# Selecting the tail of the candidates in one piece, counting with a tiny addend, and another order of a tile's steps

## The edit

- GpSimd writes the pairs of the last rectangle (8 of the 50 candidates, which can't be among the first eight) a second time, straight into `rem1`, so that VectorE's first replacement in `take` handles 42 columns instead of 50. GpSimd also makes `first` before `cand`, with a semaphore of its own.
- TensorE adds 3 x 2^-100 to the count of neighbours, in a matmul of one column per tile. With that VectorE takes the reciprocal of the count straight from PSUM, and the maximum with 1 is dropped.
- In the last tile VectorE takes all 8 heads in one call, and forms `drop` of the tile before itself; GpSimd did that until now.
- TensorE does the high products of score groups 0 and 1 before the low products of group 0. It adds the bias of `combine` last, runs `descend` before `ascend`, and turns x2 after 20 aggregation columns, not 18. At the end it keeps warm with 16 and 1 multiplications instead of 22.
- ScalarE does `mean` ahead of the first `keep_sim`, `squares_of` ahead of the second half of `mask_inv`, and `normalise` ahead of `keep_up`. GpSimd sums `e16` ahead of `mean_of`.

```diff
@@ -52,6 +52,8 @@
 assert SLOTS == [i * TOPK + j for i in range(TOPK) for j in range(TOPK) if (i + 1) * (j + 1) <= TOPK]
 FIRST_RECTS = [(0, 1, 8), (1, 1, 4), (2, 2, 2), (4, 4, 1)]
 FIRST = sum(ni * nj for _, ni, nj in FIRST_RECTS)
+HEAD = S - RECTS[-1][1] * RECTS[-1][2]
+assert all((s // TOPK + 1) * (s % TOPK + 1) > 8 for s in SLOTS[HEAD:])
 assert FIRST == sum((i + 1) * (j + 1) <= 8 for i in range(TOPK) for j in range(TOPK))
 
 
@@ -397,16 +400,21 @@
             def pairs(t, b):
 
                 pool.wait_ge(ranked, 4 * t + 4)
-                for table, rects in ((cand, RECTS), (first, FIRST_RECTS)):
+                tables = ((first[:, b], FIRST_RECTS, first_ready), (cand[:, b], RECTS, None),
+                          (rem1[:, :, HEAD:], RECTS[-1:], cand_ready))
+                for table, rects, ready in tables:
+                    if ready is cand_ready:
+                        at_least(pool, top_ready, t)
                     slot = 0
                     for i0, ni, nj in rects:
-                        o = table[:, b, :, slot:slot + ni * nj].rearrange("p h (i j) -> p h i j", j=nj)
+                        o = table[:, :, slot:slot + ni * nj].rearrange("p h (i j) -> p h i j", j=nj)
                         sx = s16[:, b, 0, :, i0:i0 + ni].rearrange("p h (i o) -> p h i o", o=1)
                         sy = s16[:, b, 1, :, 0:nj].rearrange("p h (o j) -> p h o j", o=1)
                         last = pool.tensor_tensor(o, sx.to_broadcast([P, HEADS, ni, nj]),
                                                   sy.to_broadcast([P, HEADS, ni, nj]), ALU.add)
                         slot += ni * nj
-                last.then_inc(cand_ready, 1)
+                    if ready:
+                        last.then_inc(ready, 1)
 
             def fall(t, b):
 
@@ -871,11 +881,7 @@
 
             def count_neighbours(t, b):
                 dve.wait_ge(agg_done, t + 1)
-                dve.tensor_scalar(deg1[:, b:b + 1], agg_ps[b][:, D:D + 1], 1.0, None, ALU.max).then_inc(deg_step, 1)
-
-            def one_over_count(t, b):
-                dve.wait_ge(deg_step, t + 1)
-                dve.reciprocal(rdeg[:, b:b + 1], deg1[:, b:b + 1]).then_inc(rdeg_ready, 1)
+                dve.reciprocal(rdeg[:, b:b + 1], agg_ps[b][:, D:D + 1]).then_inc(rdeg_ready, 1)
 
             count = [0, 0]
 
@@ -910,21 +916,24 @@
                 if others[2]:
                     others[2]()
 
-            def take(t, b, sb_, h0, *others):
-
-                hs = range(h0, h0 + 4)
-                best = top if t < T - 1 else last_top
-                if h0 == 0:
-                    dve.wait_ge(cand_ready, t + 1)
-                    at_least(dve, drop_ready, t)
+            def take(t, b, sb_, hs, best, *others):
+
+                if hs[0] == 0:
+                    dve.wait_ge(first_ready, t + 1)
+                    if best is top:
+                        at_least(dve, drop_ready, t)
                 n = {h: signal(dve.max(best[:, h, 0:8], first[:, b, h]), sb_) for h in hs}
                 if others:
                     others[0]()
+                if hs[0] == 0:
+                    dve.wait_ge(cand_ready, t + 1)
                 for h in hs:
+                    if h == 4 and others:
+                        others[1]()
                     dve.wait_ge(steps[sb_], n[h])
-                    n[h] = signal(dve.match_replace(rem1[:, h], best[:, h, 0:8], cand[:, b, h], TAKEN), sb_)
+                    n[h] = signal(dve.match_replace(rem1[:, h, 0:HEAD], best[:, h, 0:8], cand[:, b, h, 0:HEAD], TAKEN), sb_)
                 if others:
-                    others[1]()
+                    others[2]()
                 for h in hs:
                     dve.wait_ge(steps[sb_], n[h])
                     n[h] = signal(dve.max(best[:, h, 8:16], rem1[:, h]), sb_)
@@ -935,7 +944,7 @@
                     last = dve.match_replace(rem2[:, h], best[:, h, 8:16], rem1[:, h], TAKEN)
                     if h < HEADS - 1:
                         signal(last, sb_)
-                if h0 + 4 == HEADS:
+                if hs[-1] == HEADS - 1:
                     last.then_inc(top_ready, 1)
 
             def sum_top(t):
@@ -947,6 +956,13 @@
                 at_least(dve, pool_step, 5 * t - 3)
                 dve.wait_ge(z_step, t + 1)
                 dve.reciprocal(zrec[:], zsum[:]).then_inc(zrec_ready, 1)
+
+            def fall_top(t):
+
+                dve.wait_ge(e16_ready, t)
+                dve.wait_ge(top_ready, t + 1)
+                dve.tensor_tensor(drop[:], top[:], top[:, :, 0:1].to_broadcast([P, HEADS, TOPK]),
+                                  ALU.subtract).then_inc(drop_ready, 1)
 
             def last_tile():
 
@@ -1006,28 +1022,26 @@
                     rank(i + 1, 1 - b, b, 0, clear_other)
                     rank(i + 1, 1 - b, b, 1)
                 if i == T - 1:
-                    take(i, b, b, 0)
-                    sum_top(i - 1)
-                    one_over_sum(i - 1)
-                    take(i, b, b, 4)
+                    take(i, b, b, range(HEADS), last_top, lambda: fall_top(i - 1),
+                         lambda: sum_top(i - 1), lambda: one_over_sum(i - 1))
                     last_tile()
                     return
                 if i == T:
                     return
                 if live(0):
-                    take(i, b, b, 0)
+                    take(i, b, b, range(0, 4), top)
                 if live(1) and live(-1):
                     rank(i + 1, 1 - b, b, 2, lambda: one_over_sum(i - 1))
                 elif live(1):
                     rank(i + 1, 1 - b, b, 2)
                 if i == T - 2:
                     rank(i + 1, 1 - b, b, 3)
-                    take(i, b, b, 4)
+                    take(i, b, b, range(4, HEADS), top)
                     return
                 if live(0):
-                    take(i, b, b, 4)
+                    take(i, b, b, range(4, HEADS), top)
                 if live(3):
-                    rank(i + 1, 1 - b, b, 3, lambda: count_neighbours(i + 3, 1 - b), lambda: one_over_count(i + 3, 1 - b))
+                    rank(i + 1, 1 - b, b, 3, lambda: count_neighbours(i + 3, 1 - b))
                 elif live(1):
                     rank(i + 1, 1 - b, b, 3)
 
@@ -1172,6 +1187,8 @@
                     pe.wait_ge(mask_rest, t)
                     at_least(pe, aggn_ready, t - 1)
                 for c in range(c0, c1):
+                    if c == 1:
+                        pe.matmul(agg_ps[b][:, D:D + 1], up_rows[:], tiny[:], start=False, stop=False)
                     if c > 0:
                         pe.matmul(agg_ps[b][:, 0:D], mask[:, b, c], lo[:, c], start=False, stop=False)
                     mm = pe.matmul(agg_ps[b][:, 0:D + 1], mask[:, b, c], hi[:, c, 0:D + 1], start=(c == 0),
@@ -1198,10 +1215,9 @@
             def combine(t):
                 pe.wait_ge(lhs_ready, t + 1)
                 at_least(pe, r1_ready, t)
-                pe.matmul(ob_ps, up_rows[:], cbias[:], start=True, stop=False)
                 for q in range(4):
-                    mm = pe.matmul(ob_ps, lhs4[:, q], wab[:, q], start=False, stop=(q == 3))
-                mm.then_inc(ob_done, 1)
+                    pe.matmul(ob_ps, lhs4[:, q], wab[:, q], start=(q == 0), stop=False)
+                pe.matmul(ob_ps, up_rows[:], cbias[:], start=False, stop=True).then_inc(ob_done, 1)
 
             def turn_x2(t):
                 pe.wait_ge(x2_ready, t + 1)
@@ -1210,24 +1226,29 @@
                     mm = pe.transpose(tp2_ps[:, k * P:(k + 1) * P], x2[:, k * P:(k + 1) * P], ident[:])
                 mm.then_inc(tp2_done, 1)
 
-            def similar(t, gs=range(4)):
+            def similar(t, gs=range(4), parts=(0, 1)):
 
                 for g in gs:
-                    if t == 0 and g > 0:
-                        pe.wait_ge(lo_split, g + 2)
-                    at_least(pe, sim_ready, 4 * t + g - 1)
-                    if g == 0:
-                        pe.wait_ge(x2hi_ready, t + 1)
-                    products = [(k, x2t_hi, rhs) for k in range(KD) for rhs in (wsim_hi, wsim_lo)]
-                    products += [(k, x2t_lo, wsim_hi) for k in range(KD)]
-                    for n, (k, lhs, rhs) in enumerate(products):
-                        if t == 0 and g == 0 and lhs is x2t_hi:
-                            pe.wait_ge(hi_split if rhs is wsim_hi else lo_split, k + 1)
-                        if g == 0 and n == 2 * KD:
+                    bank = sim_ps[g % 2][:].rearrange("p a k -> p (a k)")
+                    cols = slice(g * 512, (g + 1) * 512)
+                    if 0 in parts:
+                        if t == 0 and g > 0:
+                            pe.wait_ge(lo_split, g + 2)
+                        at_least(pe, sim_ready, 4 * t + g - 1)
+                        if g == 0:
+                            pe.wait_ge(x2hi_ready, t + 1)
+                        for k in range(KD):
+                            for rhs in (wsim_hi, wsim_lo):
```

(68 more changed lines are left out.)

## What the kernel has to compute

```python
mask = (adj > 0).astype(x.dtype)
deg = jnp.sum(mask, axis=1, keepdims=True)
agg = mask @ x / jnp.maximum(deg, 1.0)
combined = jnp.concatenate([x @ W_self + b_self, agg @ W_nb + b_nb], axis=-1)
x1 = x0 + relu(combined @ W_comb + b_comb)          # x is layernorm(x0)
...
q = (x @ W_q).reshape(b, n, 2, 8, 128).transpose(2, 0, 1, 3, 4)   # x is layernorm(x1)
sim = jnp.einsum('pbnhd,hkpd->pbnhk', q, keys)      # 16 rows of 128 scores a node
sx, ix = top_k(sim[0], 16)
sy, iy = top_k(sim[1], 16)
all_scores = (sx[..., :, None] + sy[..., None, :]).reshape(b, n, 8, 256)
scores, pk_idx = top_k(all_scores, 16)
h = gelu(jnp.einsum('bnd,bnhkd->bnhk', x, down_embed[pk_idx]))
h = softmax(scores) * h
return x1 + jnp.einsum('bnhk,bnhkd->bnd', h, up_embed[pk_idx])
```

## The kernel as it stood

| | |
|---|---|
| median of 3 runs | 453.81 us (452.12 to 454.34) |
| the profiled execution | 452.8 us, its span 451.0 us |
| VectorE busy | 428.0 us (95%) |
| TensorE busy | 420.4 us (93%) |
| ScalarE busy | 354.3 us (79%) |
| GpSimd busy | 336.0 us (75%) |
| share of the chain that ended last | DVE 80%, PE 11%, issue 3% |
| 230 to 245 us, busy of 15.00 | PE 15.00, DVE 15.00, ACT 13.37, POOL 12.34, granted clock 1.00 |
| 425 to 440 us, busy of 15.00 | PE 6.34, DVE 13.98, ACT 8.06, POOL 10.62, granted clock 0.78 |

### Profiler output for the unedited kernel

The page is one execution under the profiler, slowest core; times in us unless marked ns, Lnnn a source line. Parts: engine busy times, 40 slices in busy tenths (PEclk is TensorE's granted clock), DMA queues, the critical chain, the costliest instruction groups (busy, mean ns, idle before and its releaser), DMA issues.

```text
span 451.0 us, 11117 instructions
## 1 busy us (share of the span) xinstructions
PE 420.4 (93%) x2703; PEld 292.9 (65%) x2703; DVE 428.0 (95%) x3090; ACT 354.3 (79%) x634; POOL 336.0 (75%) x822
## 2 busy tenths in 40 slices
PE   1799999999999999999999999999999999996836
PEld 1578657766776677667766776677667766773325
DVE  5785979999999999999999999999999999999995
ACT  3865548898889888988898889888988899846451
POOL 4646174777977897789778977797789777877773
PEclk9999999999999999999999999999999999999778
DMA  8996423354235423552355235522552260000001
GB/s 286 389 423 221 171 89 127 139 177 160 73 143 188 170 70 138 187 170 79 129 188 184 76 116 188 188 83 107 187 188 90 99 211 26 25 1 12 12 12 36
DMA packets 21071, 62.68 MB, mean 139 GB/s; under 512 B 2395, under 2 KB 16526, under 8 KB 17806
## 3 DMA queue, kind: packets, MB, share of 16 engines
q1 hardware_dynamic: 21006, 61.98, 39.5%
HBM read 55.42 MB, written 3.41 MB: 130 GB/s over the span
## 4 chain that ended last, share of the span: by engine, by line
DVE 80%; PE 11%; issue 3%; SPq 2%; DMA 2%; POOL 1%; ACT 1%; DVEq 0%; ACTq 0%
DVE rest L901 23%; DVE s L896 17%; DVE s L906 16%; DVE rem L925 8%; DVE rem L935 8%; DVE top L930 4%; DVE top L920 3%; PE agg_ps L1253 2%; DMA raw<-in_adj_t 2%; PE sim_ps L1119 2%; PE sim_ps L1228 1%; PE agg_ps L1177 1%; PE agg_ps L1176 1%; PE agg_ps L1137 1%; PE agg_ps L1130 1%
## 5 line engine op out<-in xcount | busy, mean ns | idle before, releaser
L1177 PE MATMUL agg_ps<-hi,mask 128*128 128x257 f16 x650 | 146.7, 273 | 0.0
L1176 PE MATMUL agg_ps<-lo,mask 128*128 128x256 f16 x625 | 139.8, 273 | 0.0
L901 DVE MATCH_REPLACE8 rest<-s,sim_sb 128x128 f32<-128x128 f32 x416 | 120.5, 378 | 0.0
L896 DVE MAX8 s<-sim_sb 128x8 f32<-128x128 f32 x416 | 99.5, 376 | 1.1 <-ACT sim_sb L666 1.0
L906 DVE MAX8 s<-rest 128x8 f32<-128x128 f32 x416 | 100.4, 383 | 0.0
L666 ACT ACTIVATE sim_sb<-sim_ps,wsim_scale 128x512 f32<-128x512 f32 x104 | 71.0, 682 | 24.4 <-PE sim_ps L1228 23.8
L1228 PE MATMUL sim_ps<-wsim_hi,x2t_hi 128*128 128x512 f16 x208 | 80.1, 385 | 0.6 <-ACT x2t_hi L659 0.6
L1228 PE MATMUL sim_ps<-wsim_lo,x2t_hi 128*128 128x512 f16 x208 | 79.9, 384 | 0.0
L901 DVE MATCH_VALUE_LOAD rest<-s,sim_sb 128x8 f32 x416 | 74.6, 179 | 0.0
L1177 PEld LDWEIGHTS agg_ps<-hi,mask 128*128 128x128 f16 x650 | 65.1, 100 | 7.7
L1176 PEld LDWEIGHTS agg_ps<-lo,mask 128*128 128x128 f16 x625 | 61.2, 98 | 7.1 <-issue 0.2
(11 more groups left out here) (163 smaller groups left out, 909.2 us busy)
## 6 DMA issues: line engine op xcount, KB each, us to landing
raw<-in_adj_t SPq DMA_DIRECT2D x25, 1664.0 KB, 7.2
x_cur<-in_x SPq DMA_DIRECT2D x25, 128.0 KB, 6.9
out_x<-out_sb SPq DMA_DIRECT2D x25, 128.0 KB, 6.3
xs_cur<-xs SPq DMA_DIRECT2D x24, 128.0 KB, 7.0
xs<-in_x SPq DMA_DIRECT2D x3, 768.0 KB, 7.2
x<-in_wq_t SPq DMA_DIRECT2D x4, 512.0 KB, 10.9
raw<-in_adj_t SPq DMA_DIRECT2D x2, 832.0 KB, 8.7
x<-in_keys_t SPq DMA_DIRECT2D x4, 256.0 KB, 11.8
```

What stands on the lines that cost most here:

```text
L896: done = [signal(dve.max(best[k][:, 0:8], sim_sb[:, b, q]), sb_) for k, q in enumerate(rows)]
L901: done[k] = signal(dve.match_replace(rest[:, k], best[k][:, 0:8], sim_sb[:, b, q], TAKEN), sb_)
L1176: pe.matmul(agg_ps[b][:, 0:D], mask[:, b, c], lo[:, c], start=False, stop=False)
L1177: mm = pe.matmul(agg_ps[b][:, 0:D + 1], mask[:, b, c], hi[:, c, 0:D + 1], start=(c == 0), stop=(c == T - 1))
```

## On the chip

Slower: a run takes 0.64% more time than it did.

The changed kernel takes 456.07 us (median of 6 runs, 455.74 to 456.40), the kernel before 452.90 us beside it. The ratio is 1.0064, with a 95% interval of 1.0047 to 1.0081: slower, by 3.2 us. The profiled execution took 456.4 us, its span 454.5 us.

The account below looks back on a forecast made before the run. VectorE was taken to bound the steady part; 3.1 us over about 24 tiles plus 0.9 us at the end made 4.0 us, to 449.8 us. Less 0.5 us for stalls: 450.3 us, 8 in 10 between 448.3 and 453.6 us.

Parts of the forecast that it names:

- In the steady part VectorE sets the pace, TensorE follows: Mid-kernel tiles: VectorE works back to back and carries 80% of the chain of waits; TensorE is busy but follows.
- With a reserve of at most 0.35 us a tile: TensorE before turning the mean: 25 waits for ScalarE make 8.8 us, 0.35 us each, its reserve at most.
- An extra matmul per tile and little reserve, 0.5 us off for stalls in the first tiles: TensorE may run ahead to regain its lead, but has an added matmul and little reserve; 0.5 us taken off the gain.
- The first score group ends later; some stalls in the first tiles: First scores end behind the second group's high products, ScalarE's mean goes ahead; slack was 0.52 us, stalls 0.5 us.
- VectorE saves 0.13 us a tile: VectorE, each tile: 0.07 us from 8 fewer columns on 8 heads, 0.06 us from the count's maximum; 3.1 us over about 24 tiles.
- The end gives 0.9 us: Last tile: no 1.0 us stand for GpSimd's drop, VectorE makes it in some 0.2 us; shorter TensorE warming; 0.9 us together.
- The strongest case for slower: Every tile: VectorE stands for the first score group, 0.2 us net, 5 us over 24 tiles; 458 us; slower by over 0.5%: 0.10.

## Looking back

### Why the prediction was wrong

- "In the steady part VectorE sets the pace, TensorE follows": right for the kernel before, but by a hair. TensorE's own sequence took 14.89 us of VectorE's 14.95 us.
- "With a reserve of at most 0.35 us a tile", taken from the wait list's 8.8 us in 25 waits for the mean: this is the step that failed. Those waits are of the weight load, which otherwise runs ahead of its matmul; most of it overlapped. From start to start the turn of the mean took 0.49 us with the wait and 0.43 us without: the reserve was 0.06 us.
- "An extra matmul per tile and little reserve, 0.5 us off for stalls in the first tiles": the term was mis-sized, for lack of a price. The one-column matmul cost 0.21 us in every tile, since it has 3 rows among matmuls of 128 rows: its weight load and the next one are not hidden. With the same product over 128 rows it held TensorE for 0.03 us, and the kernel took 450.83 us instead of 456.07 us. Added to the kernel before, with the reciprocal straight from PSUM and nothing else, it brought a tile from 14.95 to 15.10 us and the kernel from 452.40 to 454.65 us. The stalls came not in the first tiles but behind them: TensorE's lead covered the first ones, and every later tile took 15.10 us.
- The new place of the product that feeds the gelu (`descend`) wasn't priced at all. Between the 3-row bias and the 50-row product `ascend` it takes 0.58 us instead of 0.38 us; with it alone put back a tile took 14.90 us and the kernel 452.15 us. It used up just what the bias at the end had saved.
- So the main cause of the outcome is TensorE's sequence: 0.21 and 0.20 us more in each tile, 0.20 us saved around the bias, and the 0.06 us stand used up; 15.10 us against 14.95 us. Over the 22 tiles in the middle that is 2.4 us: 17 tiles at 15.10 us lose 2.6 us, and the five ahead of them, in which TensorE still had a lead, gain 0.2 us. From there on VectorE's savings ended as a stand at the first scores. The rest of the 3.5 us of span lies at the ends: 1.2 us in the opening, 1.2 us at the last tile's scores, and 1.25 us given back behind them.
- "The first score group ends later; some stalls in the first tiles": right in kind, too small. With the old score order alone put back the kernel took 453.80 us, the last tile 1.2 us less and the first tiles about 0.8 us less. The last tile was overlooked: there TensorE had stood for 3.51 us, ran at 1.2 GHz, and the four matmuls ahead of the first group's end took 1.7 us.
- "VectorE saves 0.13 us a tile": right, and hidden by TensorE. Where TensorE still had a lead, VectorE's tile took 14.89 us with the part of the count alone and 14.82 us with the gelu's product put back in the changed kernel, against 14.95 us before: 0.06 us for the count and 0.07 us for the 8 columns.
- "The end gives 0.9 us": right in kind; the same two points of the last tiles are 1.25 us closer. Which part of the change brought how much of it wasn't taken apart.
- The strongest case for slower, that TensorE can't win back its lead and VectorE stands at the first scores in every tile, 458 us, is near to what happened, but it laid this to the score order. With the old score order a tile still took 15.10 us and VectorE still stood at the first scores. With the gelu's product and the score order both put back the kernel took 449.92 us, close to the 450.3 us that had been forecast for the change as a whole; the one-column matmul of 3 rows was still in it.

### What to carry to other kernels

Where a second engine is as busy as the one that sets the pace, add up its own sequence from start to start, and take its reserve from that, not from the idle time listed at weight loads, which run ahead. A small matmul is priced by its shape among its neighbours: here it paid to give it the same number of rows as they have, even though most were padding, and to put products with few rows next to each other, so that the row count changes less often. A slower sequence can hide behind a lead for the first tiles, so look at the distance of the tiles late in the kernel. Orders that let an engine run ahead in the steady state are to be looked at once more in the first and the last tile, where there is nothing to run ahead with.

### What the runs showed of the hardware

- A matmul of one column and 3 rows between matmuls of 128 rows held TensorE for 0.20 us, and the same with 128 rows for 0.03 us.
- Four f32 matmuls of 50 columns and 128 rows took 0.58 us between a product of 3 rows and one of 50 rows, and 0.38 us between 128-row f16 matmuls. Two f32 matmuls of 50 rows took 0.62 us behind a product of 3 rows and 0.63 us behind one of 128 rows.
- The bias, `combine`'s eight matmuls, `ascend` and `descend`, with the gap ahead of them, took 3.24 us with four changes of row count on the way and 3.03 us with three.
- VectorE's recorded durations can be longer than what the instruction costs. In the kernel before the same replacement was recorded with 0.28 us at 64 us and with 0.39 us at 240 us, at the same distance of starts, 0.26 us; in the changed kernel it stayed at 0.26 to 0.28 us.
